# Attention block on one core: statistics, score order and lag of the values rearranged in the opening

## The chip, the cores and the metric

The kernel runs on one core of a Trainium2 chip. The metric is the device time of one execution in microseconds (us), as the median of several runs; a profiled execution of the same program has its own time.

## What is computed

For each of 32 images with 256 channels and 32 x 32 positions (N = 1024 tokens), in float32:

```
h = group_norm(x, 8 groups) * norm_w + norm_b
q, k, v = split(h . qkv_w^T + qkv_b)
attn = softmax(q . k^T / 16)
out = x + proj_w . (attn . v) + proj_b
```

## The kernel before

**Folding.** The weights are folded once in the opening. `wqk` and `wks` give the query-key product m (PE, L804) with its bias columns (L809, L813), `wv` and `wpt` the product w2 of value and output weights (L821). Each is scaled by its largest entry: the vector engine takes row maxima (`row_maxima`, L562), spreads the largest on a diagonal (`spread_largest`, L568), PE sums it to all partitions (`largest_everywhere`, L787), and `scale_from` (L576) makes the factors. Every float32 operand is split into two float16 parts, hi (by ACT) and lo (by the vector engine, DVE, or by POOL), and every product is three float16 matmuls per chunk of 128 channels (`split_product`, L706).

**Slots.** A slot g is one tile of 128 queries; image b has slots 8b to 8b+7, and i = g mod 8. In the PE queue a slot holds: `scores(g)`, 12 matmuls of 512 columns into one of two score banks `ps_s`; at i = 1, 2, 5, 6 a `t_piece` (the tokens times m, half of a chunk; 6 matmuls); one part of `values` (12 matmuls), lagging `LAG` = 7 slots behind; and `v_piece(g+1)`, 6 matmuls of 257 columns, whose last column is a term of the query that the softmax shift needs.

**Beside PE.** In slot g DVE does `query_term`, `v_low`, `invert(g-1)`, a `result` where one is due, `scale_inverse(g-1)`, `maximum(g)` over the scores (L483), `top_logit`, `logit_shift` (L490, L496), `probability_low(g-1)` (L512), then `t_low` (L466), and for the next image the channel statistics (L435, at i = 0 and 1), the group statistics (L443 to L454) and `normalise` (L460, at i = 2). ACT does `v_high` (L360), `probability_high(g-1)` (L373), `exponent(g)` (L365) and `t_high` (L356). The SP queue transposes p_hi and p_lo of tile g-1 by DMA (L266, L268), loads images and stores results. All engines work through their queues in the order written; semaphores join them.

**Values.** Four tiles make a half H, with two channel chunks c and two parts of the keys. `values(H, 0, 0)` waits for the transposes of all four tiles of its half (L769 to L771); `values(H, 1, 0)` for the earlier result of its chunk. Score bank g mod 2 is free for `scores(g)` once `exponent(g-2)` is done (L750).

**Opening.** PE fills waits with products of zeros (`keep_busy`, L694). Image 0 has its own path: statistics on DVE (L558), n_hi on ACT and n_lo on DVE in three spans of tokens (0:128, 128:512, 512:1024; `split_high0`, `normal_low0`), the first t piece of 128 tokens for each chunk in one bank, `scores(0)`, then the scale of w2, `v_piece(0, 0)` and the rest of t. Only then comes the shift of tile 0, since its query term is a column of `v_piece(0, 0)`.

Of the kernel before, what the change touches and what calls it, by code (L numbers as in the profile page):

```python
# [6 lines left out]
def attention_program(nc, x, small, norm_wb, qkv_w, proj_w_t, out):  # L7
# [20 lines left out]
    SLOTS = B * QT  # L28
    HALVES = 2 * B
# [3 lines left out]
    LAG = 7  # L33
    END = 4 * (HALVES - 1) + LAG + 5

    T_AT = {1: (0, 0, 1), 2: (0, 1, 1), 5: (1, 0, 0), 6: (1, 1, 0)}
    STATS_AT = {0: 0, 1: 1}
    GROUP_AT = 1  # L40
    NORMALISE_AT = 2
    HIGH_AT = {2: 0, 3: 1}
    LOAD_AT = 1

# [6 lines left out]
    pieces, uses = {}, []  # L51
# [6 lines left out]
    will_make("first")  # L58
    will_make("v", 0, 0)
    for m in range(CK):  # L60
        will_make("t", 0, m, 0, bank=False)
    for g in range(SLOTS):
        b, i = divmod(g, QT)
        if i in T_AT and b + T_AT[i][0] < B:
            will_make("t", b + T_AT[i][0], T_AT[i][1], T_AT[i][2], bank=(b > 0))
        if g + 1 < SLOTS:
            will_make("v", *divmod(g + 1, QT))
# [3 lines left out]
    with ctx:  # L71
# [31 lines left out]
        bv = sb("bv", [P, CK], f32)  # L103
        m_hi = sb("m_hi", [P, CK, C], f16)
        m_lo = sb("m_lo", [P, CK, C], f16)
        w2_hi = sb("w2_hi", [P, CK, VW], f16)
        w2_lo = sb("w2_lo", [P, CK, VW], f16)
        rowmax = sb("rowmax", [P, 2, CK], f32)
# [61 lines left out]
        w2_done = sem("w2_done")  # L170
        bout_done = sem("bout_done")
# [14 lines left out]
        gstep = sem("gstep")  # L186
        wide_ready = sem("wide_ready")
# [39 lines left out]
        def t_place(b, m, h):  # L227

            if (b, h) == (0, 0):
                return slice(P, HALF), ps_o[m][:, 0:HALF - P]  # L230
            if b == 0 or (b, h) == (1, 0):
                return slice(h * HALF, (h + 1) * HALF), ps_o[m][:, :]
            return slice(h * HALF, (h + 1) * HALF), bank_of("t", b, m, h)[:, :]

        SPANS = (slice(0, P), slice(P, HALF), slice(HALF, N))
# [5 lines left out]

        def part_at(g):

            H, k = divmod(g - LAG, 4)
            return (H, k // 2, k % 2) if g >= LAG and H < HALVES else None

        def result_at(g):

            H, k = divmod(g - LAG - 2, 4)
            return (H, k // 2) if g >= LAG + 2 and k % 2 == 0 and H < HALVES else None  # L250

        @block.sync
        def _(sp):
# [25 lines left out]

            for g in range(END):  # L280
                b, i = divmod(g, QT)
                if 1 <= g <= SLOTS:
                    transpose(g - 1)
                if i == LOAD_AT and b + XRING - 2 < B:
                    load(b + XRING - 2)
                for of in ((g,) if g < SLOTS - 1 else (g - 1, g) if g == SLOTS else ()):
                    H, k = divmod(of - LAG - 4, 4)
                    if k == 0 and 0 <= H < HALVES - 1 and H % 2 == 1:
                        sp.wait_ge(res_ready, CK * (H + 1))
                        sp.dma_start(out_v[H // 2], ximg[:, (H // 2) % XRING, :, :]).then_inc(stored[(H // 2) % XRING], 16)  # L290
# [10 lines left out]
        def _(pool):  # L301
# [27 lines left out]

            for b in range(1, B):  # L330
                inverse_deviation(b)
                for h in range(2):
                    split_low(b, h)
                if b == 1:
                    add_bias(0)
                add_bias(b)

        @block.scalar
        def _(act):
# [5 lines left out]
            def split_high0(s):  # L345

                act.wait_ge(nbias_ready, 1)
                for c in range(CK):
                    last = nc.scalar.activation(n_hi[:, 0, c, SPANS[s]], ximg[:, 0, c, SPANS[s]], ACT.Identity,
                                                bias=nbias[:, c:c + 1], scale=rstd[:, c:c + 1])  # L350
                last.then_inc(nhi0[s], 1)
# [29 lines left out]
            nc.scalar.activation(nwb[:, :, :].rearrange("p s c -> p (s c)"), ps_x[1][:, 0:2 * C], ACT.Copy).then_inc(nwb_ready, 1)  # L381
            split_high0(0)
            act.wait_ge(factor_ready, 1)
            for k in range(CK):
                nc.scalar.activation(m_hi[:, k, :], m_place(k), ACT.Copy, scale=fcols[:, 0, k:k + 1]).then_inc(mhi_ready, 1)
            split_high0(1)
            act.wait_ge(piece_done, pieces["first",] + 1)
            act.wait_ge(tbias_ready, 1)
            for m in range(CK):
                last = nc.scalar.activation(t_hi[:, 0, m, 0:P], bank_of("first")[:, m * P:(m + 1) * P], ACT.Identity,  # L390
                                            bias=tbias[:, m:m + 1])
            last.then_inc(piece_hi, 1)
            split_high0(2)
            act.wait_ge(factor_ready, 2)
            for k in range(CK):
                nc.scalar.activation(w2_hi[:, k, 0:C], w2_place[:, k, :], ACT.Copy,
                                     scale=fcols[:, 1, k:k + 1]).then_inc(w2hi_ready, 1)

            for g in range(SLOTS + 1):
                b, i = divmod(g, QT)  # L400
                if g < SLOTS:
                    v_high(b, i)
                if g == 0:
                    for m in range(CK):
                        t_high(0, m, 0)
                if g >= 1:
                    probability_high(g - 1)
                if g < SLOTS:
                    exponent(g)
                    if i in T_AT and b + T_AT[i][0] < B:  # L410
                        t_high(b + T_AT[i][0], T_AT[i][1], T_AT[i][2])
                    if i in HIGH_AT and b + 1 < B:
                        split_high(b + 1, HIGH_AT[i])

        @block.vector
        def _(dve):
# [58 lines left out]
            def query_term(b, k):  # L475

                dve.wait_ge(piece_hi, pieces["v", b, k] + 1)
                V.tensor_scalar(dquery[:, k:k + 1], bank_of("v", b, k)[:, C:VW], dconst[:, :], unscale[:, 0:1],  # L478
                                ALU.add, ALU.mult).then_inc(dq_ready, 1)
# [58 lines left out]
            step(V.memset(chan[:, :], 0.0))  # L538
# [19 lines left out]
            for c in range(CK):  # L558
                channel_stats(0, c)
# [16 lines left out]
            def scale_from(n):  # L576
                dve.wait_ge(top_done, n + 1)
                step(V.tensor_reduce(top[:, n:n + 1], ps_o[n][:, 0:P], AX.X, ALU.max))
# [28 lines left out]
            settle()  # L607
            normal_low0(0)
# [3 lines left out]
            for c in range(CK):  # L612
                step(normalise0(c, 1))
            for k in range(CK):
                dve.wait_ge(mhi_ready, k + 1)
                V.scalar_tensor_tensor(out=m_lo[:, k, :], in0=m_place(k), scalar=fcols[:, 0, k:k + 1], in1=m_hi[:, k, :],
                                       op0=ALU.mult, op1=ALU.subtract).then_inc(mlo_ready, 1)
            settle()
            normal_low0(1)
            step(normalise0(0, 2))  # L620
            dve.wait_ge(piece_hi, pieces["first",] + 1)
            for m in range(CK):
                last = V.scalar_tensor_tensor(out=t_lo[:, 0, m, 0:P], in0=bank_of("first")[:, m * P:(m + 1) * P],
                                              scalar=tbias[:, m:m + 1], in1=t_hi[:, 0, m, 0:P], op0=ALU.add, op1=ALU.subtract)
            last.then_inc(piece_lo, 1)
            step(normalise0(1, 2))
# [3 lines left out]
            dve.wait_ge(w2_done, 1)  # L630
            row_maxima(1, w2_place)
# [4 lines left out]
            spread_largest(1, raw[:, 3 * CK + 1:])  # L636
            step(V.tensor_copy(w2_hi[:, :, C:VW], dvec[:, :].unsqueeze(2)))
            settle()
            step(V.tensor_tensor(w2_lo[:, :, C:VW], dvec[:, :].unsqueeze(2), w2_hi[:, :, C:VW], ALU.subtract))
            maximum(0)  # L640
            scale_from(1)
            step(V.tensor_scalar(unscale[:, 1:2], quarter[:, 1:2], 1.0 / PSCALE, None, ALU.mult))
            for k in range(CK):
                dve.wait_ge(w2hi_ready, k + 1)
                last = V.scalar_tensor_tensor(out=w2_lo[:, k, 0:C], in0=w2_place[:, k, :], scalar=fcols[:, 1, k:k + 1],  # L645
                                              in1=w2_hi[:, k, 0:C], op0=ALU.mult, op1=ALU.subtract)
            last.then_inc(w2_ready, 1)
            settle()

            for g in range(END):  # L650
                b, i = divmod(g, QT)
                if g < SLOTS:
                    query_term(b, i)
                    if g > 0:
                        v_low(b, i)
                if 1 <= g <= SLOTS:
                    invert(g - 1)
                if result_at(g):
                    result(*result_at(g))
                if 1 <= g <= SLOTS:  # L660
                    scale_inverse(g - 1)
                if g < SLOTS:
                    if g > 0:
                        maximum(g)
                    top_logit(g)
                    logit_shift(g)
                if g == 0:
                    v_low(0, 0)
                    for m in range(CK):
                        t_low(0, m, 0)  # L670
# [7 lines left out]
                if 1 <= g <= SLOTS:  # L678
                    probability_low(g - 1)
                if g < SLOTS:  # L680
                    if i in T_AT and b + T_AT[i][0] < B:
                        t_low(b + T_AT[i][0], T_AT[i][1], T_AT[i][2])
                    if i in STATS_AT and b + 1 < B:
                        channel_stats(b + 1, STATS_AT[i])
                    if i == GROUP_AT and b + 1 < B:
                        group_stats(b + 1)
                    if i == NORMALISE_AT and b + 1 < B:
# [3 lines left out]
        def _(pe):  # L691
# [7 lines left out]
            def evacuated(*what):  # L699
# [4 lines left out]
                pe.wait_ge(piece_lo, pieces[uses[n - 2]] + 1)  # L704
# [21 lines left out]
            def t_piece(b, m, h):  # L726
                if ("t", b, m, h) in use_no:
                    evacuated("t", b, m, h)
                elif h == 1:
                    pe.wait_ge(piece_lo, pieces["t", 0, m, 0] + 1)  # L730
                elif b == 1:
                    pe.wait_ge(piece_lo, pieces["t", 0, m, 1] + 1)
                    pe.wait_ge(bout_ready, 1)
# [153 lines left out]
```

## Time and profile before

| | us |
|---|---|
| median of 3 runs (lowest, highest) | 1703.59 (1703.25, 1704.04) |
| profiled execution | 1703.9 |
| its span, first to last instruction | 1702.2 |
| PE busy (share of the span) | 1686.5 (99%) |
| DVE busy | 1294.4 (76%) |
| ACT busy | 856.1 (50%) |
| POOL busy | 258.4 (15%) |

The span is what the trace covers; the profiled execution's time is 1.7 us more. Busy is the time in which an engine has an instruction under way. The chain that ended last lies 98% on PE.

### The profile page before, as it was taken

The numbers are of one execution on the slowest core, as the hardware profiler recorded it, in microseconds if no ns is written. First come the engines' busy times: TensorE is split into PE (matmuls) and PEld (weight loads), VectorE is DVE, ScalarE is ACT, GpSimd is POOL, SyncE is SP. The second block draws the span as 40 slices with busy tenths as digits, with TensorE's granted clock in tenths as the row PEclk, the third lists the DMA queues.
The fourth block names the chain that finished last, engine by engine and source line by source line (L and its number), as shares of the span: only waits on it lengthen the run. The fifth ranks groups of instructions, "written<-read, shape, count | busy, mean of one in ns | idle before, by whom it ended". The sixth has DMA issues, their size and how long they took to land.

```text
span 1702.2 us, 23336 instructions
## 1 busy us (share of the span) xinstructions
PE 1686.5 (99%) x8548; PEld 840.8 (49%) x8548; DVE 1294.4 (76%) x2814; ACT 856.1 (50%) x1229; POOL 258.4 (15%) x164
## 2 busy tenths in 40 slices
PE   8899999999999999999999999999999999999999
PEld 4444445544444544544444544454454544444454
DVE  6877777777777787777777777877777777778764
ACT  3555545555455554455554455544555544555542
POOL 0211101111011111011111111110111110111100
PEclk8999999999999999999999999999999999999999
DMA  2656565555665555555566555555655556555555
GB/s 80 116 110 133 126 131 121 121 106 130 128 133 108 108 131 126 129 128 115 105 134 126 135 108 110 126 129 125 135 104 108 137 124 136 106 117 120 105 106 117
DMA packets 559363, 203.94 MB, mean 120 GB/s; under 512 B 541969, under 2 KB 542225, under 8 KB 559250
## 3 DMA queue, kind: packets, MB, share of 16 engines
q1 hardware_dynamic: 559104, 202.45, 56.1%
q8 instruction: 69, 1.13, 0.3%
q14 instruction: 44, 0.36, 0.1%
q10 hardware_dynamic: 146, 0.01, 0.0%
HBM read 34.61 MB, written 33.55 MB: 40 GB/s over the span
## 4 chain that ended last, share of the span: by engine, by line
PE 98%; DVE 1%; ACT 1%; issue 0%; DVEq 0%
PE ps_s L711 38%; PE ps_x L711 19%; PE ps_o L781 13%; PE ps_o L783 13%; PE ps_o L782 13%; PE ps_o L711 0%; DVE negmax L483 0%; ACT prob L365 0%; PE ps_s L804 0%; PE ps_x L697 0%; DVE t_lo L466 0%; PE ps_x L796 0%; PE ps_s L821 0%; ACT t_hi L356 0%; DVE norm L460 0%
## 5 line engine op out<-in xcount | busy, mean ns | idle before, releaser
L373 ACT ACTIVATE p_hi<-prob,inverse 128x1024 f16<-128x1024 f32 x256 | 294.0, 1148 | 401.8 <-DVE inverse L507 401.8
L365 ACT ACTIVATE prob<-ps_s,shift,unscale 128x1024 f32<-128x1024 f32 x256 | 308.2, 1204 | 259.0 <-DVE shift L496 259.0
L711 PE MATMUL ps_s<-n_hi,t_hi 128*128 128x512 f16 x1024 | 389.6, 380 | 5.6 <-DVE t_lo L466 2.5
L483 DVE TENSOR_REDUCE negmax<-ps_s 128x1 f32<-128x1024 f32 x256 | 312.3, 1220 | 108.3 <-PE ps_s L711 108.3
L711 PE MATMUL ps_s<-n_hi,t_lo 128*128 128x512 f16 x1024 | 389.5, 380 | 0.0
L711 PE MATMUL ps_s<-n_lo,t_hi 128*128 128x512 f16 x1024 | 389.4, 380 | 0.0
L781 PE MATMUL ps_o<-pt_hi,v_hi 128*128 128x512 f16 (+1 forms) x1024 | 387.2, 378 | 0.0
L782 PE MATMUL ps_o<-pt_lo,v_hi 128*128 128x512 f16 (+1 forms) x1024 | 387.2, 378 | 0.0
L783 PE MATMUL ps_o<-pt_hi,v_lo 128*128 128x512 f16 (+1 forms) x1024 | 387.2, 378 | 0.0
L512 DVE SCALAR_TENSOR_TENSOR p_lo<-prob,inverse,p_hi 128x1024 f16<-128x1024 f32 x256 | 327.8, 1280 | 1.2 <-ACT p_hi L373 1.2
L311 POOL TENSOR_TENSOR n_lo<-norm,n_hi 128x1024 f16<-128x1024 f32 x62 | 132.0, 2129 | 322.4 <-ACT n_hi L343 322.4
L478 DVE TENSOR_SCALAR dquery<-ps_x,dconst,unscale 128x1 f32<-128x1 f32 x256 | 69.0, 270 | 145.2 <-ACT v_hi L360 144.9
L306 POOL TENSOR_TENSOR rstd<-var,mhalf 128x2 f32<-128x2 f32 x32 | 22.2, 693 | 1032.7 <-DVE var L454 1032.7
L466 DVE SCALAR_TENSOR_TENSOR t_lo<-ps_x,tbias,t_hi 128x512 f16<-128x512 f32 x122 | 91.7, 751 | 91.2 <-ACT t_hi L356 91.2
L711 PEld LDWEIGHTS ps_s<-n_hi,t_lo 128*128 128x128 f16 x1024 | 100.5, 98 | 121.7 <-issue 1.3
L782 PEld LDWEIGHTS ps_o<-pt_lo,v_hi 128*128 128x128 f16 x1024 | 100.2, 98 | 120.1
L781 PEld LDWEIGHTS ps_o<-pt_hi,v_hi 128*128 128x128 f16 x1024 | 100.2, 98 | 120.1
L783 PEld LDWEIGHTS ps_o<-pt_hi,v_lo 128*128 128x128 f16 x1024 | 100.2, 98 | 120.0
L711 PEld LDWEIGHTS ps_s<-n_hi,t_hi 128*128 128x128 f16 x1024 | 100.4, 98 | 101.7 <-issue 3.2
L711 PEld LDWEIGHTS ps_s<-n_lo,t_hi 128*128 128x128 f16 x1024 | 100.5, 98 | 94.1 <-issue 1.0
L711 PE MATMUL ps_x<-w_hi,n_hi 128*128 128x257 f16 x512 | 141.0, 275 | 3.5 <-DVE w_lo L645 3.5
L711 PE MATMUL ps_x<-w_hi,n_lo 128*128 128x257 f16 x512 | 140.5, 274 | 0.0
(112 smaller groups left out, 1717.9 us busy)
## 6 DMA issues: line engine op xcount, KB each, us to landing
ximg<-in_x SPq DMA_DIRECT2D x31, 1024.0 KB, 5.3
out<-ximg SPq DMA_DIRECT2D x31, 1024.0 KB, 4.8
pt_hi<-p_hi SPq DMA_TRANSPOSE x256, 3.0
pt_lo<-p_lo SPq DMA_TRANSPOSE x256, 3.1
ximg<-in_x SPq DMA_DIRECT2D x2, 512.0 KB, 5.5
out<-ximg SPq DMA_DIRECT2D x3, 256.0 KB, 3.6
wqk<-in_qkv_w SPq DMA_DIRECT2D x1, 512.0 KB, 4.3
wv<-in_qkv_w SPq DMA_DIRECT2D x1, 256.0 KB, 6.0
```

Source lines behind the costliest of these rows:

```text
L306: G.tensor_tensor(rstd[:, :], var[:, :], mhalf[:, :], ALU.pow).then_inc(rstd_ready, 1)
L311: G.tensor_tensor(n_lo[:, b % 2, :, at], norm32[:, :, at], n_hi[:, b % 2, :, at], ALU.subtract).then_inc(nlo_ready, 1)
L365: nc.scalar.activation(prob[:, j, :], ps_s[g % 2][:, :], ACT.Exp, bias=shift[:, j:j + 1], scale=unscale[:, 0:1], accum_out=rowsum[:, j:j + ...
L373: nc.scalar.activation(p_hi[:, j, :], prob[:, j, :], ACT.Copy, scale=inverse[:, j:j + 1]).then_inc(phi_ready, 1)
L466: V.scalar_tensor_tensor(out=t_lo[:, b % 2, m, keys], in0=bank, scalar=tbias[:, m:m + 1], in1=t_hi[:, b % 2, m, keys], op0=ALU.add, op1=AL ...
L478: V.tensor_scalar(dquery[:, k:k + 1], bank_of("v", b, k)[:, C:VW], dconst[:, :], unscale[:, 0:1], ALU.add, ALU.mult).then_inc(dq_ready, 1)
L483: V.tensor_reduce(negmax[:, g % GT:g % GT + 1], ps_s[g % 2][:, :], AX.X, ALU.max, negate=True).then_inc(max_ready, 1)
L512: V.scalar_tensor_tensor(out=p_lo[:, j, :], in0=prob[:, j, :], scalar=inverse[:, j:j + 1], in1=p_hi[:, j, :], op0=ALU.mult, op1=ALU.subtra ...
L711: last = T.matmul(dst, lhs(k), rhs(k), start=(n == 1), stop=(n == 3 * chunks))
L781: T.matmul(dst, vh, pt_hi[:, r, k, columns], start=(k == 0), stop=False)
L782: T.matmul(dst, vh, pt_lo[:, r, k, columns], start=False, stop=False)
L783: last = T.matmul(dst, vl, pt_hi[:, r, k, columns], start=False, stop=(k == QT - 1))
```

## The change

Five things are changed together.

1. In the opening ACT takes mean and square sum of channel chunk 0 of image 0 (`chunk_stats`: a Copy and a Square over 1024 elements with accumulators, three small copies); DVE takes chunk 1 alone. The `keep_busy` calls are 3, 10 and 10 products instead of 3, 5, 6 and 8.
2. The first span is 256 tokens (`FIRST`), with one bank for each chunk; `scale_from(0)` comes ahead of n_lo, and n_lo of the second span behind the t_lo of the first.
3. w2 is copied to SBUF (`w32`). The query terms of tiles 0 and 1 are a product of their own (12 one-column matmuls) before `scores(1)`; `scores(0)` and `scores(1)` run ahead of every `v_piece`, whose weights are scaled behind the exponents of both tiles.
4. In slots 2 to 4 `v_piece(g+1)` follows the scores at once, and its evacuation on ACT and DVE is moved with it. Image 1 has its statistics at slots 3 and 4, its normalisation at slot 5, its t pieces at slots 6 and 7; both t pieces of the second half of image 0 are in slot 2. `add_bias(0)` on POOL comes ahead of image 1's work.
5. Half H of the values begins in slot 4H + 5 for H below 8, 4H + 6 below 16, else 4H + 7 (before: always 4H + 7). The parts go (0,0), (1,0), (0,1), (1,1) in (chunk, part) instead of chunk by chunk; results come in slots START+3 and START+4, the store of an image in slot START+4.

The core of the diff:

```diff
+    START = [4 * H + (5 if H < 8 else 6 if H < 16 else 7) for H in range(HALVES)]
+        order = [(0, 0), (1, 0), (0, 1), (1, 1)] if H < HALVES - 1 else [(0, 0), (0, 1), (1, 0), (1, 1)]
...
+        if b == 0:
+            return dict(t={2: [(0, 0, 1), (0, 1, 1)], 6: [(1, 0, 0)], 7: [(1, 1, 0)]}, stats={3: 0, 4: 1}, group=4,
+                        normalise=5, high={5: 0, 6: 1})
...
+            nc.scalar.activation(w32[:, :, :], w2_place, ACT.Copy).then_inc(w32_ready, 1)
+            exponent(0)
+            for m in range(CK):
+                t_high(0, m, 0)
+            probability_high(0)
+            exponent(1)
             act.wait_ge(factor_ready, 2)
             for k in range(CK):
+                nc.scalar.activation(w2_hi[:, k, 0:C], w32[:, k, :], ACT.Copy,
...
             maximum(0)
+            for k in range(FIRST // P):
+                query_term(0, k)
+            top_logit(0)
+            logit_shift(0)
+            maximum(1)
+            top_logit(1)
+            logit_shift(1)
             scale_from(1)
...
+            for m in range(CK):
+                t_low(0, m, 0)
+            invert(0)
+            scale_inverse(0)
...
+            probability_low(0)
+            for k in range(FIRST // P):
+                v_low(0, k)
...
+            scores(0)
+            pe.wait_ge(dcol_ready, 1)
+            for k in range(FIRST // P):
...
+            scores(1)
+            largest_everywhere(1)
+            for m in range(CK):
+                t_piece(0, m, 0)
+            for k in range(FIRST // P + 1):
+                v_piece(0, k)
+
+            for g in range(FIRST // P, END):
...
                     scores(g)
+                    if g < START[0]:
+                        v_piece(*divmod(g + 1, QT))
...
+                if g in PARTS:
+                    values(*PARTS[g])
```

## Rows read from the trace of the kernel before

**Rows 1.** The page: busy time of each engine, share of the span

```profile
PE 1686.5 (99%) x8548; PEld 840.8 (49%) x8548; DVE 1294.4 (76%) x2814; ACT 856.1 (50%) x1229; POOL 258.4 (15%) x164
```

**Rows 2.** Stretches: length, then busy time of each engine, PEclk, DMA share, GB/s

```profile
28.00:35.00 7.00, 5.72 (x21) 3.17 (x22) 2.54 (x7) 1.95 (x5) 0.00 (x0) 0.52 0.01 2
...
60.00:120.00 60.00, 58.89 (x301) 29.05 (x300) 50.10 (x108) 34.95 (x51) 15.69 (x10) 1.00 0.61 110
120.00:1690.00 1570.00, 1570.00 (x7980) 780.50 (x7978) 1200.85 (x2579) 799.04 (x1142) 237.50 (x145) 1.00 0.57 121
```

**Rows 3.** Waits of PE: us in total, times, longest

```profile
PE ps_x L711 <- DVE w_lo L645: 3.5, 1, 3.5
...
PE ps_s L711 <- ACT prob L365: 1.5, 1, 1.5
```

**Rows 4.** Timeline, PE in the opening: start us, us, engine, line

```profile
4.77 2.31 PE L697 MATMUL ps_x<-n_lo 128*128 128x512 f16 x5
...
7.31 3.76 PE L804 MATMUL ps_s<-wks,wqk 128*128 128x257 f32 x8 [0.23 <-DVE wks L547]
...
11.88 0.58 PE L813 MATMUL ps_s<-bqk,ones 128*128 128x1 f32 x4
...
12.32 1.97 PE L821 MATMUL ps_s<-wpt,wv 128*128 128x256 f32 x8
```

**Rows 5.** Timeline, DVE in the opening

```profile
12.50 0.69 DVE L564 TENSOR_REDUCE rowmax<-ps_s 128x2 f32<-128x514 f32 x1
...
22.09 1.23 DVE L592 TENSOR_TENSOR n_lo<-norm,n_hi 128x1024 f16<-128x1024 f32 x1 [0.75 <-ACT n_hi L349]
...
26.77 0.28 DVE L578 TENSOR_REDUCE top<-ps_o 128x1 f32<-128x128 f32 x1
...
28.25 0.88 DVE L645 SCALAR_TENSOR_TENSOR w_lo<-ps_s,fcols,w_hi 128x256 f16<-128x256 f32 x2 [0.49 <-ACT w_hi L396]
```

**Rows 6.** Timeline, PE in slots 2 and 5

```profile
40.45 0.38 PE L711 MATMUL ps_s<-n_hi,t_hi 128*128 128x512 f16 x1
...
43.04 0.38 PE L711 MATMUL ps_o<-n_hi,m_hi 128*128 128x512 f16 x1
...
61.83 0.38 PE L711 MATMUL ps_o<-n_hi,m_hi 128*128 128x512 f16 x1 [1.11 <-issue]
```

**Rows 7.** Groups by shape on ACT up to 62 us: busy, mean ns, idle before

```profile
L365 ACT ACTIVATE prob<-ps_s,shift,unscale 128x1024 f32<-128x1024 f32 x5 | 6.0, 1203 | 2.0 <-DVE shift L496 2.0
...
L373 ACT ACTIVATE p_hi<-prob,inverse 128x1024 f16<-128x1024 f32 x4 | 4.6, 1147 | 8.4 <-DVE inverse L507 8.4
```

**Rows 8.** Timeline, DVE in slots 0 to 4

```profile
35.75 0.42 DVE L532 SCALAR_TENSOR_TENSOR prob<-wv,nwb 128x256 f32<-128x256 f32 x1
...
36.63 1.28 DVE L435 BATCH_NORM_STATS2 stats<-ximg 128x6 f32<-128x512 f32 x2
...
38.11 0.23 DVE L478 TENSOR_SCALAR dquery<-ps_x,dconst,unscale 128x1 f32<-128x1 f32 x1
...
46.56 0.15 DVE L502 RECIPROCAL recip<-rowsum 128x1 f32<-128x1 f32 x1
...
48.46 1.28 DVE L512 SCALAR_TENSOR_TENSOR p_lo<-prob,inverse,p_hi 128x1024 f16<-128x1024 f32 x1
...
54.07 0.28 DVE L478 TENSOR_SCALAR dquery<-ps_x,dconst,unscale 128x1 f32<-128x1 f32 x1 [1.40 <-ACT v_hi L360]
...
54.60 0.15 DVE L502 RECIPROCAL recip<-rowsum 128x1 f32<-128x1 f32 x1
```

**Rows 9.** Timeline, a later image at i = 5 and 6

```profile
887.07 1.23 SPq L268 DMA_TRANSPOSE pt_lo<-p_lo  x1
...
889.03 0.38 PE L781 MATMUL ps_o<-pt_hi,v_hi 128*128 128x512 f16 x1
...
892.42 0.75 DVE L466 SCALAR_TENSOR_TENSOR t_lo<-ps_x,tbias,t_hi 128x512 f16<-128x512 f32 x1 [0.75 <-ACT t_hi L356]
```

**Rows 10.** The DMA transposes of p_lo, 256 of them, issue to landing

```profile
DMA to landing us min/median/max: 3.0/3.1/5.2
```

More of the change, by code:

```diff
@@ L56, in will_make @@
             uses.append(what)
-    will_make("first")
-    will_make("v", 0, 0)
+    for m in range(CK):
+        will_make("first", m, bank=False)
     for m in range(CK):
         will_make("t", 0, m, 0, bank=False)
[L62 to L66, printed above, removed]
+    will_make("v", 0, 0)
+    will_make("v", 0, 1)
+    for g in range(1, SLOTS):
+        if g < START[0]:
+            will_make("v", *divmod(g + 1, QT))
+        for what in t_pieces_at(g):
+            will_make("t", *what, bank=(what[0] > 0))
+        if START[0] <= g < SLOTS - 1:
             will_make("v", *divmod(g + 1, QT))
@@ L328, in _ @@
             inverse_deviation(0)
+            add_bias(0)
             for b in range(1, B):
@@ L385, in _ @@
                 nc.scalar.activation(m_hi[:, k, :], m_place(k), ACT.Copy, scale=fcols[:, 0, k:k + 1]).then_inc(mhi_ready, 1)
-            split_high0(1)
-            act.wait_ge(piece_done, pieces["first",] + 1)
+            split_high0(2, [0])
             act.wait_ge(tbias_ready, 1)
             for m in range(CK):
-                last = nc.scalar.activation(t_hi[:, 0, m, 0:P], bank_of("first")[:, m * P:(m + 1) * P], ACT.Identity,
-                                            bias=tbias[:, m:m + 1])
@@ L392, in _ @@
-            last.then_inc(piece_hi, 1)
-            split_high0(2)
+                act.wait_ge(piece_done, pieces["first", m] + 1)
+                nc.scalar.activation(t_hi[:, 0, m, 0:FIRST], ps_o[m][:, 0:FIRST], ACT.Identity,
+                                     bias=tbias[:, m:m + 1]).then_inc(piece_hi, 1)
+            split_high0(2, [1])
+            act.wait_ge(w2_done, 1)
+            nc.scalar.activation(w32[:, :, :], w2_place, ACT.Copy).then_inc(w32_ready, 1)
+            exponent(0)
@@ L400, in _ @@
+            for g in range(FIRST // P, SLOTS + 1):
                 b, i = divmod(g, QT)
+                if START[0] < g < SLOTS or g == FIRST // P:
+                    v_high(b, i)
+                probability_high(g - 1)
                 if g < SLOTS:
[L402 to L408, printed above, removed]
+                    if g < START[0]:
+                        v_high(*divmod(g + 1, QT))
@@ L409, in _ @@
                     exponent(g)
[L410 to L413, printed above, removed]
+                    for what in t_pieces_at(g):
+                        t_high(*what)
+                    if i in PLAN[b]["high"] and b + 1 < B:
+                        split_high(b + 1, PLAN[b]["high"][i])
         @block.vector
@@ L611, in _ @@
             V.tensor_scalar(tbias[:, :], raw[:, CK:2 * CK], factor[:, 0:1], 1.0 / VEC, ALU.mult, ALU.mult).then_inc(tbias_ready, 1)
-            for c in range(CK):
-                step(normalise0(c, 1))
+            settle()
+            normal_low0(0)
             for k in range(CK):
@@ L617, in _ @@
                                        op0=ALU.mult, op1=ALU.subtract).then_inc(mlo_ready, 1)
+            for c in range(CK):
+                step(normalise0(c, 1))
+            for m in range(CK):
+                dve.wait_ge(piece_hi, pieces["first", m] + 1)
+                V.scalar_tensor_tensor(out=t_lo[:, 0, m, 0:FIRST], in0=ps_o[m][:, 0:FIRST], scalar=tbias[:, m:m + 1],
+                                       in1=t_hi[:, 0, m, 0:FIRST], op0=ALU.add, op1=ALU.subtract).then_inc(piece_lo, 1)
             settle()
             normal_low0(1)
[L620 to L626, printed above, removed]
+            for c in range(CK):
+                step(normalise0(c, 2))
             settle()
             normal_low0(2)
-            dve.wait_ge(w2_done, 1)
-            row_maxima(1, w2_place)
             dve.wait_ge(factor_ready, 1)
@@ L657, in _ @@
                     invert(g - 1)
[L658 to L660 removed]
+                if g in RESULTS:
+                    result(*RESULTS[g])
+                if g <= SLOTS:
                     scale_inverse(g - 1)
                 if g < SLOTS:
[L663 to L664 removed]
+                    maximum(g)
                     top_logit(g)
                     logit_shift(g)
[L667 to L670, printed above, removed]
+                if g == 2:
```

195 lines of the change are left out of this document (114 added, 81 removed).

## The prediction

> **What bounds the kernel now.** I read the page, then the stretches, the waits of PE, and last the timelines of the opening and of one later image. PE is busy for 99% of the span [rows 1], and from 120 to 1690 us it is busy in all of the 1570.00 us, at a granted clock of 1.00 [rows 2]. PE's work can't shrink there: the change takes no large product out. Whatever is won must come from the opening and the fill, and whatever is lost appears as a hole in a PE that has none now. In the opening PE waits 3.5 us for w_lo and 1.5 us for an exponent, among smaller waits [rows 3]; after the 3.5 us it works from 28 to 35 us at a clock of 0.52, close to the lower of its two levels, 1.2 GHz [rows 2]. Its last wait ends at 61.83 us, with the t piece of slot 5 [rows 6]; from there on it runs through. At that moment scores 0 to 5, the value pieces of tiles 0 to 5, t of image 0 and the output bias are done. So my yardstick is the time at which the changed kernel has done the same work and runs on, and the holes that come after it.
>
> **Opening.** ACT's chunk statistics take 1.5 us off DVE (two halves and their merge, 36.63 to 38.11 for another image [rows 8]). They win nothing: the step behind them is the row maximum at 12.50 us, and its input, the last product of the m stage, ends at 11.88 + 0.58 = 12.46 us on PE [rows 4, 5]. DVE's wait only changes its name. What moves the m stage is the keep_busy ahead of it: five products took 2.31 us, the eight of m after them 3.76 us, while the eight of w2 with about the same columns took 1.97 us later [rows 4]. Five more products cost up to 2.3 us where the clock stays low and about half of that where it rises on the way; in that case the m products give back up to 3.76 - 1.97 = 1.8 us. Bounds -0.6 and +1.2 us; I take 0, between them. The n_lo of the last span is still the end of DVE's unbroken list, so the second half of scores(0) again starts at 22.09 + 1.23 = 23.3 us [rows 5]; the first half has its n_lo now behind two t_lo, which costs it some 0.1 us of slack and nothing more.
>
> **From there to slot 2.** Twelve matmuls of a score take 43.04 - 40.45 = 2.59 us at the full clock [rows 6]. So: half a score 1.3, the query terms 0.9 (no row shows a one-column float16 product; between 0.6, at the 2.59 / 12 of a score for 128 columns instead of 512, and 1.7, at the 0.58 / 4 of float32 ones [rows 4]; nearer the first, as these are float16 like the pieces), scores(1) 2.6 and the way out 0.2 give 28.3 us. PE then does the rest of t and stands, as v_piece(0, 0) waits for w2_lo. That chain: maximum to shift 1.7 (the step 46.56 to 49.74 without its ends [rows 8]), scale to w2_lo 26.77 to 29.13 = 2.4 [rows 5], between them two t_lo of 256 columns 0.9 and the inverse 0.3, and on ACT probability_high 1.15 and the exponent of tile 1 with 1.2 [rows 7], which now stand ahead of w2_hi in its queue. Together 7.7: w2 is ready at 36.0 us, after a hole of 6 us where there was one of 3.5. Three value pieces (six matmuls of 257 columns, 0.65 us each at the rate of a score) and scores(2) are 2.0 + 2.6 us at the full clock and twice that at half. After its smaller hole the kernel of before stayed low for most of 7 us [rows 2]; I take 5 us at half, which loses 2.5: scores(2) ends at 43.1 us (bounds 40.6 and 45).
>
> **Slots 2 to 4 are DVE's.** It now has no gap: a step from reciprocal to p_lo is 48.46 + 1.28 - 46.56 = 3.2 us, a query term with v_lo 54.60 - 54.07 = 0.5, the folding of the value bias 36.63 - 35.75 = 0.9, a chunk's statistics 1.5 [rows 8], a t_lo 0.7 [rows 9]. Slot 2: 2.9 (no reciprocal) + 0.9 + 0.5 + two t_lo 1.4. Slot 3: 3.2 + 0.5 + 1.5. Slot 4 to the end of p_lo of tile 3: 3.3. Sum 14.2 us, so 57.4 us; the transpose lands 3.1 us later [rows 10], at 60.5 us. PE's own work from 43.1 us (scores 3 to 5, three value pieces, two t pieces, the bias) is 13.3 us, so it comes to values(0, 0, 0) at 56.4 us and stands for 4.1 us. **Fill: 61.83 - 60.5 = 1.3 us won**, the same work being done.
>
> **What the early values cost.** First the clock. The hole of 3.5 us, which ended as w_lo did at 29.1 us, was followed by work at 0.52; the one of 1.5 us, for an exponent, lies in the fill, and from 60 us on the clock is 1.00 [rows 2, 3, 5]. A hole of 4.1 us is nearer the first. Bounds: nothing, or half of some 6 us = 3; I take 2.2 us. The Trainium skill, "TensorE: Matmul & The Clock Gate", section "Why this matters for your kernels", asks for no long idle time between bursts of matmuls, since the clock goes back to half rate; by that rule the sum is 1708.8, by the row of the short hole alone 1706.6. Second, **a hole in each image with a lag of five**. A later image of the trace shows it without being changed: the transpose of the fourth tile's p_lo is issued at 887.07 and lands at 890.2, and PE comes to the values of slot i = 5 at 889.03 [rows 9, 10]. Now that slot holds values of an older half; with a lag of five it holds those of this tile's half, and PE stands 1.15 us. DVE's work up to that point is the same (one result moves from i = 3 to i = 4, both ahead of this p_lo). Odd halves need theirs at i = 1, behind the lightest slots of an image; I take nothing for them. Halves 2, 4 and 6: 3 x 1.15 = 3.45 us. Third, the step from five to six leaves slot 37 without values. There PE reaches the second t piece of slot 38 at 889.03 + 0.65 + 2.59 = 892.3 in that image's time, and its bank waits for the t_lo that ends at 892.42 + 0.75 [rows 9]: 0.9 us. The same step at slot 70 falls on the second t piece of a pair, whose bank is free: nothing. From half 16 on all is as before, the tail too. The store moves to i = 5, behind the transposes of that slot, and needs a result of the same slot: nothing waits for it. add_bias(0) now stands ahead of image 1's deviation on POOL; it starts in slot 4 ahead of p_lo, while DVE has p_lo, a query term, statistics and group statistics to do before the deviation is asked for, over 3 us: nothing (POOL is busy for 15% of the span [rows 1]).
>
> **The sum**, against the profiled 1703.9 us (span 1702.2): -1.3 + 2.2 + 3.45 + 0.9 = +5.25, so 1709.1; the median of the runs is 0.3 lower, so **1708.8 us**, slower. With its terms at their bounds this case reaches from 1704.5 (a warm clock and the early end of slot 2) to 1712.5.
>
> **Rivals.** *The values are in time (faster, 0.16).* If p_lo of tile 3 came 4.1 us earlier, PE would go on at 56.4 us with a warm clock, 5.4 us ahead of before, and with the same haste no later hole: 1698.2 us. For it: DVE is freed of 1.5 us in the opening and of image 1's statistics in slots 0 and 1. Against it: DVE's list of slots 2 to 4 has no gap to take 4.1 us from. It decides at the landing of the transpose ahead of PE's arrival. *The clock holds (0.12).* PE passes its hole at 1.00, as after the hole of 1.5 us: 1706.6, within 0.2%. *No later holes (0.13).* PE, thrown back in the fill, stays behind the transposes in images 1 to 3, and the sum is 1704.5. Against it: in the later image PE had run through for 800 us, and the transpose is late for i = 5 all the same. *The opening is late (slower, 0.12).* The ten zero products hold m back by 1.2 us and scores(0) and scores(1) run partly at half clock, 0.7 us more: 1710.7. *The statistics don't do what they say* is in the forecast: m ends them, whoever makes them.
>
> **How the numbers follow.** The forecast has 0.47, of which 0.05 lies within 0.2% (3.4 us, about what a measurement of this kernel tells from no change). Slower 0.42 + 0.12 = 0.54; within 0.2% 0.05 + 0.12 + 0.13 = 0.30; faster 0.16. The range goes from 1702.5, which leaves out most of the faster case, to 1712.0.
>
> **What would show it.** Right: the row maximum still starts within 1.3 us of 12.5 us; PE waits some 6 us for w2_lo and some 4 us for a transpose ahead of its first values, with a clock near 0.5 behind both; three waits of about 1.2 us, 52 us apart, ahead of the values of slots 13, 21 and 29; one of about 0.9 us near slot 38; and a full clock without a wait from there on. Wrong: a PE that meets its first values before 57 us, no clock below 1.00 after 45 us, or a stretch from 60 to 300 us without a wait.

## The result and the profile after

The changed kernel takes 1707.45 us (median of 8 runs, 1705.56 to 1708.37) against 1703.34 us for the kernel before (median of 8, 1700.60 to 1704.04): ratio 1.0024, 95% interval [1.0015, 1.0033]. It is **slower by 4.1 us**. Its profiled execution took 1705.56 us with a span of 1703.8 us, 1.6 us more than the span before. That execution is the fastest of the eight; why the runs differ by 2.8 us is part of what follows.

The page of the kernel after, busy time of each engine (before: [rows 1]):

```profile
PE 1683.3 (99%) x8561; PEld 839.6 (49%) x8561; DVE 1291.2 (76%) x2811; ACT 860.6 (51%) x1237; POOL 258.3 (15%) x164
```

PE has thirteen more instructions, and is busy for 3.2 us less in a span that is longer by 1.6: it stands more. The waits of PE after: us in total, times, longest (before: [rows 3]).

```profile
PE ps_o L840 <- DMA pt_lo<-p_lo: 6.7, 4, 4.1
PE ps_x L772 <- DVE w_lo L702: 5.9, 1, 5.9
PE ps_s L772 <- DVE n_lo L637: 2.4, 2, 1.8
...
PE ps_x L772 <- DVE t_lo L508: 0.3, 1, 0.3
```

The first line is new: four times PE stands for a transposed p_lo ahead of values. The timeline of PE shows where (start us, us, engine, line); for two of the waits the matmul ahead of it is shown too.

```profile
57.90 0.38 PE L840 MATMUL ps_o<-pt_hi,v_hi 128*128 128x512 f16 x1 [4.07 <-DMA pt_lo<-p_lo]
...
61.77 0.57 PE L842 MATMUL ps_o<-pt_hi,v_lo 128*128 128x512 f16 x1
62.17 0.27 PE L772 MATMUL ps_x<-w_hi,n_hi 128*128 128x257 f16 x1
...
112.77 0.38 PE L772 MATMUL ps_x<-n_hi,m_lo 128*128 128x512 f16 x1
113.80 0.38 PE L840 MATMUL ps_o<-pt_hi,v_hi 128*128 128x512 f16 x1 [0.65 <-DMA pt_lo<-p_lo]
...
166.56 0.38 PE L840 MATMUL ps_o<-pt_hi,v_hi 128*128 128x512 f16 x1 [0.66 <-DMA pt_lo<-p_lo]
...
219.97 0.38 PE L840 MATMUL ps_o<-pt_hi,v_hi 128*128 128x512 f16 x1 [1.31 <-DMA pt_lo<-p_lo]
...
275.59 0.39 PE L772 MATMUL ps_x<-n_hi,m_hi 128*128 128x512 f16 x1 [0.27 <-DVE t_lo L508]
```

The stretches of PE behind the first values and later (length, PE busy, PEclk, DMA share, GB/s; before: [rows 2]):

```profile
57.00:58.00 1.00, 0.10 (x1) 1.00 0.09 16
58.00:59.00 1.00, 1.00 (x5) 0.87 0.00 0
59.00:60.00 1.00, 1.00 (x3) 0.50 0.00 0
60.00:61.00 1.00, 1.00 (x4) 0.50 0.36 73
61.00:62.00 1.00, 1.00 (x4) 0.50 1.00 189
62.00:63.00 1.00, 1.00 (x8) 0.93 0.73 144
...
160.00:250.00 90.00, 88.03 (x449) 1.00 0.56 117
250.00:300.00 50.00, 49.73 (x254) 1.00 0.61 127
300.00:1690.00 1390.00, 1390.00 (x7065) 1.00 0.57 121
```

The reader is to see three things. PE reaches the point that stood at 61.83 us before [rows 6] at 57.90 us now, 3.93 us earlier. Behind the hole the granted clock is 0.50, 1.2 GHz: the twelve matmuls of the first values last from 57.90 to 62.17, 4.27 us instead of the 2.59 of twelve at the full clock, 1.68 us lost. And after that PE, which ran without a gap from 120 to 1690 us before, stands ahead of the values of slots 13, 21 and 29 and of the t piece of slot 38. A row shows a little less than such a hole costs, since a matmul's 0.38 us reaches past the 0.216 us (the pitch) at which the next one could start: 112.77 to 113.80 is 1.03 us, 0.81 over the pitch, for a shown 0.65. By the pitch the four holes and a short one at scores(8) are 0.81 + 0.82 + 1.47 + 0.43 + 0.18 = 3.71 us. The account of this execution closes: -3.93 + 1.68 + 3.71 = +1.5 us, where the spans differ by 1.6.

### The profile page after: what moved, and what is told of

It is laid out like the page before. It is cut to its first block, busy times and chain, and to the rows that moved or that the text cites. A ratio compares the mean times of both kernels' runs of the same rounds, so it can differ in the third digit from the quotient of the medians.

```text
span 1703.8 us, 23366 instructions
## 1 busy us (share of the span) xinstructions
PE 1683.3 (99%) x8561; PEld 839.6 (49%) x8561; DVE 1291.2 (76%) x2811; ACT 860.6 (51%) x1237; POOL 258.3 (15%) x164
## 4 chain that ended last, share of the span: by engine, by line
PE 91%; DVE 5%; ACT 2%; issue 1%; DMA 1%; DVEq 0%
PE ps_s L772 36%; PE ps_x L772 18%; PE ps_o L840 12%; PE ps_o L841 12%; PE ps_o L842 12%; DVE negmax L529 1%; DMA pt_lo<-p_lo 1%; ACT prob L399 1%; DVE t_lo L508 1%; DVE p_lo L558 0%; DVE ntop L536 0%; DVE norm L502 0%; DVE v_lo L514 0%; ACT t_hi L390 0%; PE ps_x L755 0%
## 5 line engine op out<-in xcount | busy, mean ns | idle before, releaser
L772 PE MATMUL ps_x<-w_hi,n_hi 128*128 128x257 f16 (+1 forms) x516 | 141.8, 275 | 5.9 <-DVE w_lo L702 5.9
L772 PE MATMUL ps_x<-w_hi,n_lo 128*128 128x257 f16 (+1 forms) x516 | 141.3, 274 | 0.0
```

Of the source, the lines that this page charges most:

```text
L772: last = T.matmul(dst, lhs(k), rhs(k), start=(n == 1), stop=(n == 3 * chunks))
```

## The experiments

The median of the kernel before was 1703.3 us beside all of them.

**First: which part costs what.** Four edits of the changed kernel, run together.

Step 2, `e2_step2`: the lag of five for two halves alone, image 0's.

```diff
-    START = [4 * H + (5 if H < 8 else 6 if H < 16 else 7) for H in range(HALVES)]
+    START = [4 * H + (5 if H < 2 else 6 if H < 16 else 7) for H in range(HALVES)]
```

> The changed kernel with a lag of five for halves 0 and 1 alone, six up to half 15. Theory: the hole of 4.1 us ahead of the first values stays, with its clock; the holes at slots 13, 21 and 29 go, and the small one of the step from five to six comes at slot 14 in place of slot 38: 2.5 to 3 us less than the changed kernel, about 1704.7. Rival (the step needs a full pipeline, and in image 1 it makes a hole of its own of 2 us or more): no gain. Rival (holes of under 1.5 us are made up for later): no gain.

Measured 1703.56 us (1701.97 to 1704.82), ratio to before 1.0002 [0.9993, 1.0011]; 3.9 us less than the changed kernel, where 2.5 to 3 were expected. PE's only wait for a transpose is the first one, and the stretch from 120 us on is full:

```profile
PE ps_o L840 <- DMA pt_lo<-p_lo: 4.1, 1, 4.1
```

```profile
120.00:1690.00 1570.00, 1570.00 (x7980) 1.00 0.57 121
```

**The later holes are what makes the change slower**: without them the kernel is as fast as before.

The other direction, `e6_lag5_long`: a lag of five for 48 halves.

```diff
+    START = [4 * H + (5 if H < 48 else 6 if H < 56 else 7) for H in range(HALVES)]
```

> The changed kernel with a lag of five for halves below 48 (six below 56, then seven), so that 23 even halves behind the first, in place of 3, meet their values in slot 8b + 5. Theory: one hole of 0.65 to 1.3 us in each image, 20 more of them: 14 to 28 us more than the changed kernel, 1721 to 1735. Rival (only the images of the fill are late, and the later ones have their transposes in time): within 1.5 us of 1707.5.

Measured 1724.52 us (two runs), 17.1 more than the changed kernel, for 20 more waits, 0.85 us each. The waits of PE:

```profile
PE ps_o L840 <- DMA pt_lo<-p_lo: 20.6, 24, 4.1
```

So one such hole stands in each image with a lag of five, for as long as that lag lasts; PE's being thrown back in the fill doesn't end them.

A lag of six, `e1_lag6`, with both t pieces of image 1 in slot 7:

```diff
+    START = [4 * H + (6 if H < 16 else 7) for H in range(HALVES)]
...
+            return dict(t={2: [(0, 0, 1), (0, 1, 1)], 7: [(1, 0, 0), (1, 1, 0)]}, ...
```

> The changed kernel with the values one slot later: halves below 16 begin in slot 4H + 6, and both t pieces of image 1 come in slot 7, behind the values. Theory (the holes ahead of values cost the time, and the clock behind the first of them): scores(6) fills the 4.1 us hole, so the first values are met near 58 us with no hole of over 1 us and a clock of 1.00, and the four later holes (0.7 + 0.7 + 1.3 + 0.3) are gone: 7 us less than the changed kernel, about 1700.5, and 2 to 4 us less than the kernel before. Rival (the new opening itself is slow, by its order of scores and value weights): the later holes go, the rest stays, 1704.5. Rival (holes in the fill are hidden by later slack): no change, 1707.5.

Measured 1704.43 us (ratio 1.0009 [1.0, 1.0018]), 4 us more than expected. The late holes are gone, and the first one is 0.43 us; but two new waits stand in slot 7, where both t pieces now come together:

```profile
PE ps_x L772 <- DVE t_lo L508: 3.6, 1, 3.6
...
PE ps_x L772 <- DVE v_lo L514: 1.7, 1, 1.7
```

What PE saves ahead of the first values, at 58.10 us, it stands for 10 to 17 us later, and behind the longer of the two waits the clock falls: 0.50 from 77 to 79 us, 1.70 us lost. The time is that of the rival that called the opening slow (1704.5), but by these two waits and not by the opening.

A warm clock, `e3_warm`: products ahead of the first values, into a bank that they overwrite.

```diff
+                if g == START[0]:
+                    pe.wait_ge(piece_lo, pieces["t", 0, 1, 1] + 1)
+                    for _ in range(17):
+                        T.matmul(ps_o[1][:, :], n_hi[:, 0, 0, 0:P], n_hi[:, 0, 0, 0:HALF], start=True, stop=True)
```

> The changed kernel with 17 products of 512 columns, whose result nobody reads, ahead of the wait for the first values. Theory: the first values still begin at the landing of the same transpose, within 0.3 us, but at a clock of 1.00 in place of 0.5; the later holes stay: 1.9 to 3 us less than the changed kernel, about 1705. Rival (the clock behind the hole costs nothing, since the later holes or DVE set the pace there): no change in time although the clock is up.

Measured 1704.79 us, 2.7 less than the changed kernel. The stretches of PE around the first values with the products:

```profile
55.00:60.00 5.00, 4.59 (x22) 1.00 0.34 65
60.00:65.00 5.00, 5.00 (x28) 1.00 0.55 107
```

and of the changed kernel without them:

```profile
55.00:60.00 5.00, 2.10 (x7) 0.87 0.35 67
60.00:65.00 5.00, 5.00 (x23) 0.79 0.55 107
```

The first values start at 57.86 us with the products, as without them (57.90). The transpose lands no earlier; the products only keep PE at work until then, so what they win is the clock behind the hole.

**Second: the opening, and the list that makes the first hole.** `e4_kb5` takes the products ahead of m back to five, `e5_dvestats` gives DVE both chunks' statistics again.

```diff
-            keep_busy(10)
+            keep_busy(5)
```

> The changed kernel with 5 instead of 10 zero products ahead of the m stage. Theory (the longer run of products lets the clock rise before m, and that is why the row maximum came at 11.45 us): the eight m products take 3.7 us again instead of 1.90, the row maximum starts at 12.1 to 12.5 us, and the time is 0.7 to 1.0 us longer than the changed kernel's: 1708.3 us. Rival (ACT's share of the statistics alone brought the row maximum forward): it starts at 11.45 us again and the time is the same.

```diff
-            chunk_stats()
...
-            channel_stats(0, 1)
+            for c in range(CK):
+                channel_stats(0, c)
```

> The changed kernel with the statistics of both chunks of image 0 on DVE, as before; the zero products stay at 10. Theory (both causes are needed: PE ends m at 11.41 us, but DVE with both chunks is through with the variance at 12.55 us only): the row maximum starts at 12.5 us, as before, although PE's m is done at 11.4; the time is 1.0 us longer than the changed kernel's, 1708.4 us. The prediction's statement that the statistics win nothing would hold only if the row maximum still came at 11.45 us.

Measured 1705.82 and 1705.52 us: both below the changed kernel, where both were expected above it. The openings of both, of the changed kernel and of `e8_stats4` below, whose opening is the changed kernel's own; the products (L755), m (L863), and DVE's row maximum (L609). The changed kernel:

```profile
4.77 3.68 PE L755 MATMUL ps_x<-n_lo 128*128 128x512 f16 x10
8.29 1.90 PE L863 MATMUL ps_s<-wks,wqk 128*128 128x257 f32 x8
...
11.45 0.69 DVE L609 TENSOR_REDUCE rowmax<-ps_s 128x2 f32<-128x514 f32 x1 [0.34 <-PE ps_s L872]
```

`e8_stats4`:

```profile
4.77 4.45 PE L755 MATMUL ps_x<-n_lo 128*128 128x512 f16 x10
9.01 2.72 PE L863 MATMUL ps_s<-wks,wqk 128*128 128x257 f32 x8
...
13.01 0.69 DVE L609 TENSOR_REDUCE rowmax<-ps_s 128x2 f32<-128x514 f32 x1 [1.89 <-PE ps_s L872]
```

`e4_kb5`:

```profile
4.77 2.31 PE L755 MATMUL ps_x<-n_lo 128*128 128x512 f16 x5
7.31 3.00 PE L863 MATMUL ps_s<-wks,wqk 128*128 128x257 f32 x8 [0.22 <-DVE wks L593]
...
11.58 0.69 DVE L609 TENSOR_REDUCE rowmax<-ps_s 128x2 f32<-128x514 f32 x1 [0.46 <-PE ps_s L872]
```

`e5_dvestats`:

```profile
9.01 2.02 PE L863 MATMUL ps_s<-wks,wqk 128*128 128x257 f32 x8
...
12.46 0.69 DVE L609 TENSOR_REDUCE rowmax<-ps_s 128x2 f32<-128x514 f32 x1
```

The same ten products and the same m take 3.68 + 1.90 us in one execution and 4.45 + 2.72 in another: the clock rises at a different moment of the opening from one execution to the next. In the trace's record of the granted clock, the first 1.00 begins at 7.53 us in the changed kernel's first profile and at 10.67 us in `e8_stats4`, 3.14 us later; the row maximum starts 1.56 us later, half of that. (Ahead of this first entry the record is empty, and a stretch's PEclk reads 1.00 there whatever PE's pace.) In the eleven profiled executions here that have the changed kernel's opening, the rise lies between 7.46 and 10.67 us and the row maximum between 11.42 and 13.01, 12.2 in the mean; in the kernel before, they lie at 11.27 and 12.50 us [rows 5].

My theory that the ten products bring the row maximum forward falls. With five products it started at 11.58 us at a rise at 9.39 us, where two executions with ten, whose rises at 9.17 and 9.92 us lie on either side, have it at 12.27 and 12.64. At the same rise five more products cost some 0.8 us, an estimate from these three. So the 1.05 us by which the changed kernel's first profile was early was an early rise, and not a gain of the change. With the statistics on DVE the row maximum starts at 12.46, without a wait, although PE ended m at 12.26 (11.68 + 0.58): there DVE's list is the limit.

Why these two kernels run some 2 us faster than the changed one is settled only in part. For `e4_kb5` there are the 0.8 us of the products; its holes are those of the changed kernel. In `e5_dvestats` the hole of slot 29 is shown as 0.62 us where it was 1.31, though the edit touches nothing near it. The remainder stays open.

`e8_stats4`: image 1's statistics of chunk 0 behind p_lo of tile 3 (and the loop over a slot's chunks that this needs).

```diff
-            return dict(t=..., stats={3: 0, 4: 1}, group=4,
+            return dict(t=..., stats={4: (0, 1)}, group=4,
```

> The changed kernel with the statistics of image 1's chunk 0 moved from slot 3 to slot 4, behind the p_lo of tile 3; nothing else. Theory (the hole ahead of the first values is the sum of DVE's list): a chunk's statistics are 1.50 us of that list, so p_lo of tile 3 begins at 51.8 us instead of 53.31, and the hole is 2.6 us instead of 4.1. With the same low clock behind it the time is 1.5 us less, 1705.9 us; with a clock that holds some 2 us less again, 1703.9. Rival (DVE's whole list up to the normalisation of image 1 is the bound, and what is moved comes back as a wait between slots 5 and 8): the hole is shorter, other waits grow by as much, 1707.4 us. Second rival (the landing of the transpose or another engine sets the hole): it stays at 4 us.

Measured 1704.80 us. The hole ahead of the first values:

```profile
57.58 0.38 PE L840 MATMUL ps_o<-pt_hi,v_hi 128*128 128x512 f16 x1 [3.09 <-DMA pt_lo<-p_lo]
```

It shrank by 1.0 us of the 1.5 taken out; 0.36 us of the difference is a wait of DVE for scores(4), which had been hidden. DVE's list does set the first hole. The time fell by 2.7 us, more than the hole did; the account below has 0.9 us less lost to the clock in its profile, which one profile can't put down to the edit.

**Third: a control, the fill without early values, and what is left to win.**

`e12_after_again` is the changed kernel once more, timed beside the next three.

> The changed kernel as it is, timed again beside the others. Its first eight runs stood at 1705.6 to 1706.0 and at 1707.1 to 1708.4 us. Theory (the level of a run is set by how long the clock stays low behind the two holes and by when it rises in the opening, and both differ from run to run): again both groups, a median between 1705.8 and 1707.5 us, and a row maximum anywhere between 11.4 and 13.0 us in the profile. Rival (the first median was the changed kernel's fixed cost): 1707.0 to 1708.0 us.

Measured 1708.03 us (5 runs, 1707.35 to 1708.76), ratio 1.0033 [1.002, 1.0045], 0.5 above the theory's range and at the upper end of the rival's. Of the two groups that the theory expected only the upper one came; all thirteen runs of this kernel lie between 1705.56 and 1708.76, ten of them at 1707.06 or above. Its profile shows the row maximum at 12.70 us, the first hole again 4.07 us, and behind it a longer stretch at the low clock:

```profile
59.00:60.00 1.00, 0.22 (x1) 0.50 0.01 2
60.00:61.00 1.00, 1.00 (x3) 0.50 0.00 0
...
63.00:64.00 1.00, 1.00 (x4) 0.50 0.88 163
...
65.00:66.00 1.00, 1.00 (x9) 1.00 0.51 95
```

The first values take 59.78 to 64.77 us here, 4.99 us, 2.40 lost. It is this execution, at 1708.27 us, that stands for the typical run, not the first profile.

`e11_lag7`: all values seven slots behind, the rest of the change kept.

```diff
+    START = [4 * H + 7 for H in range(HALVES)]
```

> The changed kernel with all values seven slots behind, as before; the rest of the change stays. Theory (what bounds the fill is DVE's list up to image 1's t, whether PE has values or not): no wait for a pt_lo anywhere, but PE now stands for the t pieces of image 1 in slots 6 to 8, and as it has less work in hand than with a lag of six (1704.4) it loses about as much again as a part of values, 2.6 us: 1705.5 to 1707.5 us. Rival (the early values are all of what the change loses, and its opening and order are a gain by themselves): 1703.4 us or less, no wait above 1.5 us between 40 and 120 us.

Measured 1708.14 us, 0.6 above the range that I gave, and far from the rival's. No transpose is waited for, but ahead of image 1's first t piece PE stands once, for twice as long:

```profile
66.79 0.58 PE L772 MATMUL ps_x<-n_hi,m_hi 128*128 128x512 f16 x1 [8.33 <-POOL n_lo L331]
```

The wait stands ahead of a t piece of image 1, as I had expected, but it ends with POOL's n_lo (64.53 to 66.65 us), which itself waited for ACT's n_hi. The change puts image 1's preparation in slots 3 to 5; early values are what PE can do meanwhile, and they are not a pure loss.

Then the combinations. `e7_step2_warm` joins `e2_step2` and `e3_warm`.

> The lag of five kept for the first two halves alone, and 17 zero-value-free products of n_hi into a bank that is overwritten later, put ahead of the first values, so that PE doesn't stand while the first transpose is on its way. Theory (three costs that add up: the late holes of slots 13, 21, 29 and 38, the low clock behind the hole of 4.1 us, against a fill that is won): each part alone took 3.9 and 2.7 us off the changed kernel, together 6.6 less the few tenths that the two share, so 1701.0 us (1700.3 to 1701.7), 2.3 us faster than the kernel before; in the profile no wait for pt_lo above 1.3 us, no clock below 1.00 from 45 us on, no wait from 70 us on above 0.5 us. Rival (the two share one cause, a clock that falls at the holes, so that the gains overlap): 1703 to 1704 us.

Measured 1701.34 us (1700.46 to 1702.85), ratio 0.9993 [0.9985, 1.0002]: the two parts add up, though against the kernel before, whose own runs spread from 1700.4 to 1704.5, the interval still holds no change.

`e9_warm_both` adds 26 products in the hole ahead of v_piece(0, 0).

```diff
+            pe.wait_ge(prob_ready, 1)
+            for _ in range(26):
+                T.matmul(ps_s[0][:, 0:HALF], n_hi[:, 0, 0, 0:P], n_hi[:, 0, 0, 0:HALF], start=True, stop=True)
             for k in range(FIRST // P + 1):
                 v_piece(0, k)
```

> The changed kernel with the lag of five for two halves alone, the 17 products ahead of the first values, and 26 more of the same kind in the hole of 5.9 us ahead of v_piece(0, 0), in a score bank that is free there. Theory (the hole's price is the low clock behind it): v pieces and scores(2) run at full clock, scores(2) ends at 38.3 us plus the opening's own shift instead of 40.5, DVE's list begins 1.5 to 2.2 us earlier, and the time is 1699.1 to 1699.9 us, against 1701.3 without the 26. Rival (the hole itself, or DVE's list behind it, is the price and the clock's fall is hidden by it): 1701.0 to 1701.6 us.

Measured 1700.10 us (1698.75 to 1701.27), ratio 0.9984 [0.9976, 0.9993]. The stretches of PE with the 26 products:

```profile
30.00:35.00 5.00, 4.92 (x23) 1.00 0.22 42
35.00:40.00 5.00, 4.49 (x29) 1.00 0.50 92
```

and in `e7_step2_warm`:

```profile
30.00:35.00 5.00, 0.69 (x4) 0.76 0.27 52
35.00:40.00 5.00, 5.00 (x22) 0.56 0.62 152
```

That is 0.2 above the theory's range and 0.9 below the rival's: less was won than the clock gave back, 1.2 us where the profile of `e7_step2_warm` had lost 2.55 to it.

`e10_all` is the same with `e8_stats4`'s edit and 12 products in the second hole.

> The same with image 1's statistics of chunk 0 in slot 4, behind p_lo of tile 3, and 12 products instead of 17 ahead of the first values. Theory (the two edits add up, the first values begin 1.0 us earlier as they did with the statistics moved alone): 1698.2 to 1699.0 us, the fastest of all. Rival (DVE owes image 1 the same work by slot 6, so that the 1.0 us comes back as a wait for t_lo or n_lo of image 1): as without it, 1699.1 to 1699.9 us, with such a wait of about 1 us between 65 and 80 us.

Measured 1699.78 us (1698.97 to 1700.45), ratio 0.9983 [0.9974, 0.9992], **faster than both kernels, by 3.6 us than before**. The step from 1700.10 is within the spread; the rival was right, what is taken from one place returns at another:

```profile
66.06 0.38 PE L772 MATMUL ps_x<-n_hi,m_hi 128*128 128x512 f16 x1 [0.90 <-POOL n_lo L331]
```

**The account over all profiles.** Lost to the clock is the sum, over stretches of 1 us, of PE's busy time times (1 - granted clock). Row maximum is where it starts. Rest is the span less both losses and less the start of the row maximum past 11.45 us. All are in us.

| kernel | span | lost 26 to 46 us | lost 46 to 80 us | row maximum | rest |
|---|---|---|---|---|---|
| before | 1702.2 | 2.92 | 1.70 | 12.50 | 1696.5 |
| changed | 1703.8 | 2.26 | 1.70 | 11.45 | 1699.8 |
| changed, e12 | 1706.5 | 2.90 | 2.45 | 12.70 | 1699.9 |
| e1_lag6 | 1702.7 | 2.31 | 1.70 | 11.58 | 1698.6 |
| e2_step2 | 1702.9 | 2.86 | 2.44 | 12.64 | 1696.4 |
| e3_warm | 1701.9 | 2.23 | 0.00 | 11.42 | 1699.7 |
| e4_kb5 | 1703.1 | 1.40 | 1.60 | 11.58 | 1700.0 |
| e5_dvestats | 1704.2 | 2.61 | 1.71 | 12.46 | 1698.9 |
| e6_lag5_long | 1721.8 | 2.67 | 1.70 | 12.27 | 1716.6 |
| e7_step2_warm | 1699.6 | 2.55 | 0.00 | 12.03 | 1696.5 |
| e8_stats4 | 1703.2 | 1.35 | 1.71 | 13.01 | 1698.6 |
| e9_warm_both | 1698.5 | 0.00 | 0.00 | 12.95 | 1697.0 |
| e10_all | 1698.6 | 0.00 | 0.00 | 12.84 | 1697.2 |
| e11_lag7 | 1706.2 | 2.36 | 3.00 | 11.66 | 1700.6 |

The rest of the changed kernel is the same in both its profiles and in `e3_warm`, within 0.2 us, though their spans differ by 4.6. It is 3.2 to 3.4 us above before, and falls back to before's, 1696.4, when the later holes go. Before also lost 1.60 us to the clock between 21 and 25 us, where the others lost nothing; the table leaves that out. DVE stood 0.52 us for scores(0) there, so some 0.5 us of it reached the path to w_lo, and before's rest would be nearer 1696.0. In `e6_lag5_long` the rest is 16.8 us above the changed kernel's, 0.84 for each of the 20 further holes, so they and not the clock made it longer. In `e9_warm_both` the rest rises by 0.5 us: not all that the clock gave back was on PE's path.

## Why the prediction was right, and where its terms were off

The direction, the range (1702.5 to 1712.0) and the mechanism held; 1708.8 us was forecast, 1.35 above the first median and 0.8 above the second. The sizes of single terms were further off, and in the first profile part of that was the luck of an early clock. By its steps:

- **The opening: "I take 0" was off for the execution that was profiled**, where the row maximum came 1.05 us early. That is below the bound of -0.6, and over all eleven executions it was -1.1 to +0.5, -0.3 in the mean. What failed is the bounding: I priced the keep_busy as if the clock's rise had one place, and it moves from execution to execution. At the same rise the longer keep_busy costs some 0.8 us, the estimate from `e4_kb5` above. With it fell "the statistics win nothing": where the clock rises early, m is done ahead of the 12.46 us to which DVE's two chunks hold the row maximum.
- The query terms, 0.9 forecast, took 0.3 us (23.23 to 23.53 on PE): one-column matmuls of 16 bits follow each other in 0.025 us, below both of my bounds. The hole ahead of w2 was 5.93 us where 6 was forecast; the clock behind it was half, and lost 2.3 and 2.9 us in the changed kernel's two profiles, where 2.5 was forecast.
- **DVE's list of slots 2 to 4** took 13.9 us (40.71 to 54.59) where 14.2 was forecast, and PE stood for 4.07 us where 4.1 was. The change in the list, in `e8_stats4`, moved the hole as a list would.
- **The fill's gain, 1.3 us, was mis-sized**: 3.93 us in the first profile and 61.83 - 59.78 = 2.05 in the second, the difference being the opening's start (1.25 us) and the length of the first stretch at half clock (0.6). In the first profile DVE's list began at 40.71 us where the forecast has 43.1; the second half of scores(0), at 21.92 us for 23.3, and the query terms make 2.0 us of that.
- **The clock behind the hole**, 2.2 us, was 1.68 and 2.40; by `e3_warm`'s times 2.7. The Trainium skill, "TensorE: Matmul & The Clock Gate", section "Why this matters for your kernels", advises against long idle time between bursts of matmuls, since the clock goes back to half rate; the trace agrees, with 0.50 behind the hole, and 1.00 where products filled it and the first values began at the same 57.9 us. But before lost 1.70 us between 46 and 80 us as well, where my sum counted nothing; only the yardstick of the same work done kept this from being an error in the sum. The prediction's reading of PE's waits before hid it: it names 3.5 and 1.5 us "among smaller waits", and the same list has a longer one than 1.5, whose hole of 2.15 us ends at 51.38 us, just ahead of that stretch at half clock:

```profile
PE ps_s L711 <- DVE t_lo L466: 2.5, 2, 2.2
```

- **The holes of slots 13, 21 and 29** were three, as forecast, with 0.81 + 0.82 + 1.47 = 3.1 us for 3.45; the one of slot 38 was 0.43 for 0.9, and a short one ahead of scores(8) added 0.18. In the account `e2_step2` gives 3.4 us for the three alone, since the small one stays and only moves to slot 14; `e6_lag5_long` gives 0.85 us for each further one, where I had 1.15 from the transpose and the values of one later image [rows 9, 10].
- Of the rivals, "no later holes" is excluded by the waits, "the clock holds" by the rows at 0.50, and "values in time" by the hole; "the opening is late" happened in some executions, by at most 0.5 us.
- The lower end of the forecast case, 1704.5, isn't what its named bounds add up to: 1708.8 - 2.2 for a warm clock - 2.5 for the early end of slot 2 is 1704.1. The measured time lies above both.

## What to carry to other kernels

A part that is moved earlier pays only if its last input is early in every round of the loop: one round of the steady state, read in the unchanged trace, told of the holes that made this change slower. A hole on PE costs its length and, behind the long ones here, a slow clock as well (0.50 behind 4.07 us, 1.00 behind 0.65 to 1.31 us); where the hole can't be closed, throwaway products into a bank that is free give the second part back (2.7 us here; with both holes filled and the late values mended the kernel is 3.2 us faster than before). Before two profiles are compared, take out what the clock lost in each: one kernel's spans differed by 2.7 us for that and the opening's start alone.

## What was unexpected of the hardware

The granted clock behind one and the same hole of 4.07 us stayed low for different times: twelve matmuls took 4.27 us in one execution and 4.99 in another, and behind the 5.93 us hole between 1.35 and 2.9 us were lost. Its rise in the opening moved too, with ten products of 3.64 to 4.45 us. The Trainium skill, "TensorE: Matmul & The Clock Gate", section "Part 1: The HAM clock gate (the "warmup" mystery)", warns that the number of matmuls at the low clock differs between runs of one kernel; the traces agree, with the row maximum at 11.45 and 12.70 us in two executions of the changed kernel, and at 11.42 to 13.01 in all that share its opening. And in the kernel before the clock fell soon behind a hole of only 2.15 us, which ended at 51.38 us, as PE's stretches there show; no run shows whether this hole alone brought it down:

```profile
51.00:52.00 1.00, 0.62 (x3) 1.00 1.09 208
52.00:53.00 1.00, 1.00 (x4) 0.62 0.27 51
53.00:54.00 1.00, 1.00 (x4) 0.50 0.00 0
...
55.00:56.00 1.00, 1.00 (x6) 0.68 0.00 0
```
